# Gate and up by one level of Strassen's algorithm over both token halves, zero points taken off on VectorE, down over all inner columns in PSUM

## What was changed

The core's 1,024 tokens and the 2,048 contracted columns are each cut in two halves, and so is each block of 256 inner columns. Each of 64 jobs (32 blocks, gate and up in turn) then is a product of 2 x 2 blocks, done as seven block products of 8 matmuls each, in place of eight. The activation sums that the products need are made once, on VectorE, in the output projection, after its 13th tile. For each job VectorE takes 128 off the weights and forms the sums of weight blocks; ScalarE copies four of the seven products out of PSUM, VectorE makes six combinations and GpSimd two, each of 512 columns. The inner rows of all tokens are kept: 16 of 32 blocks in SBUF, 14 stored to HBM and read back ahead of down, two in a ring. Down runs once for all tokens, over all 64 inner blocks in eight PSUM banks, with 128 taken off its weights by VectorE. The matmuls with ones and with -128 are gone. The output projection's result plus the rows of x goes to HBM and is read back at the end; VectorE adds it, in place of ScalarE and GpSimd.

The diff, cut to its core (removed functions are those printed above):

```diff
+PRODUCTS = [(1, 4), (3, 0), (0, 3), (4, 2), (2, 1), (5, 5), (6, 6)]
...
+        for dst, f, t in ((self.bc[0], 0, 0), (self.bc[1], 1, 1), (self.x1u, 0, 1), (self.x2t, 1, 0)):
+            e.dma_start(out=dst[:, :], in_=d["xns"][:, 8 * f:8 * f + 8, t * 512:(t + 1) * 512]).then_inc(self.s_xl, 16)
         for n in range(32, 48):
             self.load_wo(e, n)
...
+        for j in range(2):
+            self.load_job(e, j)
         for n in range(48, 64):
             self.load_wo(e, n)
...
+        for j in range(2, NJ):
+            self.load_job(e, j)
+            if j >= 37 and j % 2:
+                self.spill_h(e, (j - 5) // 2)
+        self.load_job(e, NJ)
+        self.load_job(e, NJ + 1)
+        e.wait_ge(self.s_h, 64)
+        for q in range(2):
+            self.load_ds(e, q)
+        for p in range(28, 30):
+            e.wait_ge(self.s_hd[p % 2], 16 * 7)
+        e.wait_ge(self.s_m, 7 * NJ)
+        for i in range(14):
+            e.dma_start(out=self.hback[i][:, :], in_=d["hs"][i, :, :]).then_inc(self.s_hb, 16)
+        for k in range(2, 32):
+            self.load_job(e, NJ + k)
+            if k in (10, 18):
+                q = k // 8 + 1
+                e.wait_ge(self.s_dv, 8 * (q - 1))
+                self.load_ds(e, q)
+        for r in range(8):
+            e.wait_ge(self.s_st[r], 16 * 4)
...
+    def load_job(self, e, j):
+        if j >= 2:
+            e.wait_ge(self.s_pr, j - 1)
+        src = self.d["dwp"][j - NJ, :, :] if j >= NJ else self.d["ubp" if j % 2 else "gbp"][j // 2, :, :]
+        e.dma_start(out=self.wr[j % 2][:, :], in_=src).then_inc(self.s_lw[j % 2], 16)
+    def spill_h(self, e, p):
+        if p < 30:
+            e.wait_ge(self.s_h, 2 * p + 2)
+            e.dma_start(out=self.d["hs"][p - 16, :, :], in_=self.hring[p % 2][:, :]).then_inc(self.s_hd[p % 2], 16)
...
+            e.wait_ge(self.s_poa, i - 1)
...
-    def ffn_tensor(self, e):
...
-    def hsum_tensor(self, e, tg, ic):
...
+    def gate_tensor(self, e):
+        e.wait_ge(self.s_bc, 5)
+        e.wait_ge(self.s_poa, 32)
+        for j in range(NJ):
+            e.wait_ge(self.s_pr, j + 1)
+            for i, (w, b) in enumerate(PRODUCTS):
+                n = 7 * j + i
+                if n >= 8:
+                    self.taken_tensor(e, n - 8)
+                for c in range(8):
+                    m = e.matmul(self.bank[n % 8][:, :], self.wc[j % 2][:, w * 1024 + c * 128:w * 1024 + (c + 1) * 128],
+                                 self.bc[b][:, c * 512:(c + 1) * 512], start=(c == 0), stop=(c == 7))
+                m.then_inc(self.s_m, 1)
+    def taken_tensor(self, e, n):
+        j, i = n // 7, n % 7
+        if i in (0, 2, 5, 6):
+            e.wait_ge(self.s_sn, 4 * j + {0: 1, 2: 2, 5: 3, 6: 4}[i])
+        else:
+            e.wait_ge(self.s_c, 6 * j + {1: 4, 3: 3, 4: 6}[i])
+    def down_tensor(self, e):
+        for k in range(32):
+            q, kk = k // 8, k % 8
+            e.wait_ge(self.s_pr, NJ + k + 1)
+            if k == 0:
+                e.wait_ge(self.s_h, 32)
+            if k == 4:
+                e.wait_ge(self.s_hb, 16 * 14)
+            if k == 7:
+                e.wait_ge(self.s_h, 64)
+            for tb in range(8):
+                if kk == 0 and q:
+                    e.wait_ge(self.s_dv, 8 * (q - 1) + tb + 1)
+                elif kk == 0:
+                    self.taken_tensor(e, 7 * NJ - 8 + tb)
+                for i in range(8):
+                    m = e.matmul(self.bank[tb][:, :], self.inner(8 * kk + i, tb),
+                                 self.wc[k % 2][:, i * 512:(i + 1) * 512], start=(kk == 0 and i == 0),
+                                 stop=(kk == 7 and i == 7))
+                if kk == 7:
+                    m.then_inc(self.s_dt, 1)
+                elif tb == 7:
+                    m.then_inc(self.s_dk, 1)
+    def inner(self, block, tb):
+        p, o = block // 2, block % 2 * 1024 + tb * 128
+        rows = self.hres[p] if p < 16 else self.hback[p - 16] if p < 30 else self.hring[p % 2]
+        return rows[:, o:o + 128]
...
-    def ffn_vector(self, e):
...
+    def out_vector(self, e):
         e.tensor_scalar(self.r1p[:, 0:NTO], self.rstd[:, 0:NTO], 1.0, None, ALU.add)
         e.tensor_mul(self.nmr[:, 0:NTO], self.ngm[:, 0:NTO], self.rstd[:, 0:NTO]).then_inc(self.s_r1p, 1)
...
+        e.wait_ge(self.s_r1p, 1)
+        for i in range(32):
+            tb, r = LATE[i] % NTO, i % 6
+            e.wait_ge(self.s_xs[r], 16 * (i // 6 + 1))
+            self.vmark(e.tensor_scalar(self.xst[r][:, :], self.xst[r][:, :], self.r1p[:, tb:tb + 1],
+                                       self.nmr[:, tb:tb + 1], ALU.mult, ALU.add))
+            if 2 <= i < 8:
+                e.wait_ge(self.s_pp, i - 1)
+                e.wait_ge(self.s_vself, self.nv)
+                self.vmark(e.tensor_add(self.xst[r][:, :], self.xst[r][:, :], self.early[i - 2][:, :]))
+            e.wait_ge(self.s_po, i + 1)
+            e.wait_ge(self.s_vself, self.nv)
+            e.tensor_add(self.xst[r][:, :], self.po[i % 2][:, :], self.xst[r][:, :]).then_inc(self.s_poa, 1)
+            if i == 12:
+                self.rows_of_products(e)
+        self.prep_first(e, 0)
+        self.prep_second(e, 0)
+    def rows_of_products(self, e):
+        e.wait_ge(self.s_xl, 64)
+        x1t, x2u, x1u, x2t = self.bc[0], self.bc[1], self.x1u, self.x2t
+        for dst, one, two, op in ((2, x1t, x2u, ALU.add), (3, x1u, x2u, ALU.subtract), (4, x2t, x1t, ALU.subtract),
+                                  (5, x1t, x1u, ALU.add), (6, x2t, x2u, ALU.add)):
+            e.tensor_tensor(self.bc[dst][:, :], one[:, :], two[:, :], op).then_inc(self.s_bc, 1)
+    def prep_first(self, e, j):
+        wr, wc = self.wr[j % 2], self.wc[j % 2]
+        e.wait_ge(self.s_lw[j % 2], 16 * (j // 2 + 1))
+        if j == 0:
+            e.wait_ge(self.s_woc, 64)
+        elif j <= NJ + 1:
+            e.wait_ge(self.s_m, 7 * (j - 1))
+        elif (j - NJ) % 8 == 1:
+            e.wait_ge(self.s_dt, j - NJ - 1)
+        else:
+            k = j - NJ - 2
+            e.wait_ge(self.s_dk, k - k // 8 + 1)
+        if j >= NJ:
+            e.tensor_scalar(wc[:, 0:4096], wr[:, :], -128.0, None, ALU.add).then_inc(self.s_pr, 1)
+            return
+        self.vmark(e.tensor_scalar(wc[:, 0:2048], wr[:, 2048:4096], -128.0, None, ALU.add))
+        self.vmark(e.tensor_scalar(wr[:, 0:2048], wr[:, 0:2048], -128.0, None, ALU.add))
+        e.wait_ge(self.s_vself, self.nv)
+        e.tensor_add(wc[:, 2048:4096], wr[:, 0:2048], wc[:, 0:2048])
+    def prep_second(self, e, j):
+        wr, wc = self.wr[j % 2], self.wc[j % 2]
+        e.tensor_add(wc[:, 4096:5120], wc[:, 0:1024], wc[:, 1024:2048])
+        e.tensor_tensor(wc[:, 5120:6144], wr[:, 1024:2048], wc[:, 0:1024], ALU.subtract)
+        e.tensor_tensor(wc[:, 6144:7168], wr[:, 0:1024], wc[:, 1024:2048], ALU.subtract).then_inc(self.s_pr, 1)
+    def gate_vector(self, e):
+        for j in range(NJ):
+            p = j // 2
+            b, a, x = (self.bank[(7 * j + i) % 8] for i in (1, 3, 4))
+            dst = self.su if j % 2 else self.sg[p % 2]
+            c1t, c1u, c2t, c2u = (dst[:, 512 * i:512 * i + 512] for i in range(4))
+            self.prep_first(e, j + 1)
+            e.wait_ge(self.s_sn, 4 * j + 1)
+            e.wait_ge(self.s_m, 7 * j + 2)
+            if p >= 2 - j % 2:
+                e.wait_ge(self.s_h, 2 * p if j % 2 else 2 * p - 2)
+            e.tensor_add(c2t, b[:, :], self.sd[:, :]).then_inc(self.s_c, 1)
+            if j + 1 < NJ:
+                self.prep_second(e, j + 1)
+            e.wait_ge(self.s_sn, 4 * j + 2)
+            e.wait_ge(self.s_m, 7 * j + 4)
+            e.tensor_add(c2u, a[:, :], self.scg[:, :]).then_inc(self.s_c, 1)
+            e.tensor_add(c1t, a[:, :], self.sd[:, :]).then_inc(self.s_c, 1)
+            e.wait_ge(self.s_c, 6 * j + 2)
+            e.tensor_tensor(c2u, c2u, b[:, :], ALU.subtract).then_inc(self.s_c, 1)
+            e.wait_ge(self.s_m, 7 * j + 5)
+            e.tensor_add(c1u, x[:, :], self.scg[:, :]).then_inc(self.s_c, 1)
+            e.wait_ge(self.s_c, 6 * j + 3)
+            e.tensor_tensor(c1t, c1t, x[:, :], ALU.subtract).then_inc(self.s_c, 1)
+    def down_vector(self, e):
+        for k in range(32):
+            if k < 31:
+                self.prep_first(e, NJ + k + 1)
+            if k % 8 < 7:
+                continue
+            q = k // 8
+            e.wait_ge(self.s_ds[q % 2], 16 * (q // 2 + 1))
+            for tb in range(8):
+                n = 8 * q + tb
+                e.wait_ge(self.s_dt, n + 1)
+                if n >= 2:
+                    e.wait_ge(self.s_do, n - 1)
+                else:
+                    e.wait_ge(self.s_h, 64)
+                e.tensor_mul(self.dtmp[n % 2][:, :], self.bank[tb][:, :], self.dsc[q % 2][:, :]).then_inc(self.s_dv, 1)
+                e.wait_ge(self.s_dv, n + 1)
+                e.wait_ge(self.s_la[tb], 16 * (q + 1))
```

(223 more changed lines are left out.)

91 lines of the change are left out of this document (8 added, 83 removed).

## The program it belongs to

```python
xn = layernorm(x)                                   # x: (4, 2048, 2048)
Xn = layernorm(xn) * ln_w + ln_b
Q, K, V = split(Xn @ W_in)                          # 16 heads of 128, rotary on Q and K
attn = softmax(rope(Q) @ rope(K).T / sqrt(128)) @ V @ W_out + xn
g = xn @ ((gate_w - 128) * gate_scale[:, None]).T   # gate_w: (8192, 2048), integers 0 to 255
u = xn @ ((up_w   - 128) * up_scale[:, None]).T
h = silu(g) * u
ffn = h @ ((down_w - 128) * down_scale[:, None]).T  # down_w: (2048, 8192)
out = x + attn + ffn
```

## Baseline

| what | value |
|---|---|
| time, median of 3 runs | 2530.2 us (2519.89 to 2904.49) |
| time of the profiled execution | 2522.98 us |
| its span, slowest core | 2521.3 us |
| TensorE busy | 2376.8 us (94%) |
| VectorE busy | 754.1 us (30%) |
| ScalarE busy | 772.2 us (31%) |
| GpSimd busy | 536.8 us (21%) |
| mean granted TensorE clock of that core | 0.977 |

### Its profile

The page is one execution under the profiler, slowest core; times in us unless marked ns, Lnnn a source line. Parts: engine busy times, 40 slices in busy tenths (PEclk is TensorE's granted clock), DMA queues, the critical chain, the costliest instruction groups (busy, mean ns, idle before and its releaser), DMA issues.

```text
span 2521.3 us, 33658 instructions; the slowest of 8 cores (2508.3 to 2521.3 us)
## 1 busy us (share of the span) xinstructions
PE 2376.8 (94%) x11896; PEld 1179.1 (47%) x11896; DVE 754.1 (30%) x759; ACT 772.2 (31%) x1218; POOL 536.8 (21%) x475
## 2 busy tenths in 40 slices
PE   3899999999999968999999998999699999989996
PEld 2555564655646533444444443444244444434442
DVE  6747767677676765000000000111100000000111
ACT  5556566565665653121111110000011111110000
POOL 2233423334233041211111110000111111110000
PEclk8999999999999989999999998999899999999998
DMA  9732111321212063524333342555334343433553
GB/s 276 210 105 69 55 57 54 96 68 56 63 54 69 5 184 119 170 100 160 141 145 156 135 166 104 181 194 171 133 143 157 134 167 134 155 137 136 190 184 108
DMA packets 83232, 324.28 MB, mean 129 GB/s; under 512 B 9472, under 2 KB 13696, under 8 KB 60288
## 3 DMA queue, kind: packets, MB, share of 16 engines
q1 hardware_dynamic: 73856, 305.35, 35.1%
q10 hardware_dynamic: 9216, 16.78, 2.3%
HBM read 305.84 MB, written 16.25 MB: 128 GB/s over the span
## 4 chain that ended last, share of the span: by engine, by line
PE 90%; DMA 5%; DVE 2%; issue 1%; ACT 1%; POOL 1%; SPq 0%; ACTq 0%; DVEq 0%; POOLq 0%
PE bank L747 35%; PE bank L768 18%; PE bank L568 13%; PE bank L563 9%; PE bank L626 4%; PE bank L663 4%; PE bank L725 2%; DMA wof<-wop 2%; DMA xst<-xb 2%; PE bank L782 1%; PE bank L677 1%; PE bank L609 1%; PE bank L536 1%; DMA wstage<-dwp 1%; PE bank L690 1%
## 5 line engine op out<-in xcount | busy, mean ns | idle before, releaser
L747 PE MATMUL bank<-xnfm,wstage 128*128 128x512 bf16 x4096 | 909.8, 380 | 23.2 <-ACT sgp L1215 13.1
L747 PEld LDWEIGHTS bank<-xnfm,wstage 128*128 128x128 bf16 x4096 | 401.8, 98 | 510.8 <-issue 31.2
L768 PE MATMUL bank<-wstage,hfm 128*128 128x512 bf16 x2048 | 452.7, 382 | 15.1 <-DMA wstage<-dwp 15.1
L1181 ACT ACTIVATE ebig<-bank,biasc 128x512 bf16<-128x512 f32 x512 | 350.0, 686 | 291.9 <-PE bank L626 284.4
L568 PE MATMUL bank<-xn,wbf 128*128 128x512 bf16 x1536 | 382.7, 379 | 4.0 <-ACT xn L1131 2.7
L1283 POOL TENSOR_TENSOR hfm<-sgp,sup 128x512 bf16<-128x512 f32 x128 | 161.9, 1265 | 807.8 <-ACT sup L1218 807.8
L768 PEld LDWEIGHTS bank<-wstage,hfm 128*128 128x128 bf16 x2048 | 199.0, 98 | 260.7 <-issue 29.6
L990 DVE CAST hsr<-bank 1x512 bf16<-1x512 f32 x2 | 1.4, 678 | 995.8 <-PE bank L782 995.8
L1215 ACT ACTIVATE sgp<-bank,gsc_sb 128x512 f32<-128x512 f32 x128 | 87.9, 687 | 633.0 <-PE bank L747 353.2
L563 PE MATMUL bank<-wbf,xn 128*128 128x256 bf16 x2048 | 261.7, 274 | 0.0
L1308 POOL CAST wbf<-wf 128x512 bf16<-128x512 f32 x192 | 203.5, 1090 | 238.6 <-PE bank L563 153.3
(11 more groups left out here) (74 smaller groups left out, 1268.7 us busy)
## 6 DMA issues: line engine op xcount, KB each, us to landing
wstage<-gbp SPq DMA_DIRECT2D x64, 1024.0 KB, 5.1
wstage<-ubp SPq DMA_DIRECT2D x64, 1024.0 KB, 7.2
wstage<-dwp SPq DMA_DIRECT2D x32, 2048.0 KB, 8.8
wf<-wip SPq DMA_DIRECT2D x192, 256.0 KB, 3.7
xt<-xb SPq DMA_DIRECT2D x16, 1024.0 KB, 12.0
wof<-wop SPq DMA_DIRECT2D x64, 256.0 KB, 3.9
xst<-xb ACTq DMA_DIRECT2D x32, 256.0 KB, 6.2
out<-out_acc ACTq DMA_DIRECT2D x32, 256.0 KB, 4.4
```

Of the source, the lines that this page charges most:

```text
L747: m = e.matmul(dst[:, :], src[:, c * 256 + i2 * 128:c * 256 + i2 * 128 + 128], self.xnfm[:, c * 1024 + tg * 512:c * 1024 + tg * 512 + 512] ...
L768: m = e.matmul(self.pd[tb][:, :], self.hfm[:, (pc * 16 + i) * 512 + tb * 128:(pc * 16 + i) * 512 + tb * 128 + 128], self.dw2[par][:, i * 5 ...
L1181: e.activation(self.ebig[:, kb * 512:kb * 512 + 512], self.psc[n % 2][:, :], AF.Exp, bias=self.biasc[g % 2][:, hh:hh + 1], scale=SCALE).th ...
```

## Timing with the edit

The kernel now needs 5.9% less time.

The changed kernel takes 2378.71 us (median of 4 runs, 2373.07 to 2383.47), the kernel before 2530.66 us. The ratio is 0.9412, with a 95% interval of 0.9373 to 0.9451: faster by 5.9%. The medians are over all runs; the ratios, here and in the experiments, leave out runs in which the cores of one die had a lower clock, as in the one of the four runs of the kernel before that took 2904.49 us.

The account below looks back on a forecast made before the run. The prediction took TensorE to be the limit in gate and up. Its terms summed as 2523 - 138 - 23 - 15 + 30 = 2377 us, given as 2380 us, range 2345 to 2450.

Parts of the forecast that it names:

- A matmul's price: Gate and up: 640 fewer matmuls, column sums included, at 0.216 us each, 138 us less.
- VectorE fits under TensorE: Gate and up jobs: VectorE's passes take 9.9 us if 16-bit operands halve them, hidden under TensorE's 12.1 us.
- the rival that forecast about 2600 us: Gate and up: passes at float32 durations, VectorE sets 15.6 us a job, 224 us more; chance of slower 0.10.
- The seams: Between the two token halves: one pass removes the seam and most of 23.2 us idle TensorE; 23 us less.
- The end: After the last matmuls: only one scaling, one addition and one store remain, about 8 us; 15 us less.
- What was added: On the path: activation sums, preparing first weights, 7.3 MB of inner rows read back ahead of down weights; 30 us allowed.

## Review

### Why the prediction was right, and which of its terms were not

**The main cause.** The kernel is 5.9% faster mainly because gate and up need 3,584 matmuls in place of 4,096 and TensorE runs them without a gap. With eight block products put back and the single pass, the zero points on VectorE and the new down kept, the kernel took 2480.8 us, 0.9832 of the time before against 0.9412: seven products are worth some 106 us of about 149, and TensorE's work in the gate stage alone went from 775.6 to 885.9 us. The rest of the change gains 1.7%.

**A matmul's price (right).** The prediction took 0.216 us for each of 640 matmuls that go, 138 us. In the changed kernel a product costs 775.6 / 3,584 = 0.2164 us at a granted clock of 1.00, the 2.4 GHz level. The 32 matmuls with -128, not counted in the 640, add 7 us.

**VectorE fits under TensorE (right, with little to spare).** The prediction saw that VectorE's passes would set the job at 15.6 us if they ran at the float32 durations, and hide at about 9.9 us if purely 16-bit operands halved them. VectorE was busy 681 of 775 us, 10.6 us a job, and TensorE needed 12.1. Three more passes a job made the kernel about 130 us slower than the change, with TensorE waiting 92.0 us for weights: the room is about 1.5 us a job, and the rival that forecast about 2600 us, with VectorE setting the job, had the right next limit. The halving came out only for passes that GpSimd left alone: of 1,024 columns with two 16-bit inputs 0.68 us, of 2,048 columns 1.23 with two inputs and 0.68 with one. On average the six weight passes of a job took 7.4 us by their durations, where the forecast had 5.7 and the passes at their shortest add up to 4.6; the rest is waiting for GpSimd, which the forecast did not price. The Trainium skill, page "VectorE: DVE Perf Modes", section "What auto-detection actually checks", says that all-16-bit operands engage faster modes; the trace agrees, with 0.68 us against 1.23 for float32, each the shortest pass of 1,024 columns with two inputs.

**The seams (mis-sized).** A seam is a place where one stage or one half of the tokens hands over to the next and TensorE waits. "Most of its 23.2 us of idle TensorE" counted one row, the gate matmuls' own waits. Down and the column sums had their own (15.1 and 4.2 us), and behind the waits TensorE ran slower. At 0.216 us each, the 6,304 matmuls of gate, up and down before need 1361.7 of 1419.8 us, and the 5,632 after 1216.5 of 1239.4: 58 us beyond streaming became 23, of which 20.3 are the new wait in down. By the same count, 52 of the 58 us lie in three places: 27 between the two halves (128 matmuls in 55 us), near the forecast, and 13 and 12 where gate hands over to down in either half (98 matmuls in 34 us, 108 in 35), which the forecast left out. A window around the middle seam of the kernel before shows the slow clock (start and end, length, then busy us of TensorE matmul, weight load, VectorE, ScalarE and GpSimd, then the granted clock, the DMA share and GB/s):

```profile
1784.00:1814.00 30.00, 16.44 (x65) 6.89 (x66) 4.50 (x6) 1.15 (x2) 0.00 (x0) 0.78 0.63 221
```

**The end (nearly right).** 15 us were forecast, 18.7 measured: the span now ends 4.5 us after the last matmul.

**What was added (mis-sized, the other way).** "I allow 30 us" for activation sums, first weights and the inner rows that come back. It was 55.8 us in the output projection and 20.3 us in down, 76 together. The three items that it named took some 35 us of that, close to the forecast: about 9 for the activation sums, 5.3 for the first weights, 20.3 for the third block of down weights, issued behind 7.3 MB of inner rows. What the step put at nothing is that the projection's result now goes to HBM and the x rows come in during this stage, on the DMA engines that bring the output weights. With those loads and stores left out the stage took 126.5 us in place of 162.7, the output weights landed 4.3 us after their issue in place of 7.5, and TensorE's wait for them was gone, as was VectorE's wait of 21.8 us for x rows: 36 us of the stage.

The errors nearly cancel: 35 us too little gained at the seams, 7 for the matmuls with -128 and 4 at the end, against 46 us too little added. That is why 2380 us met 2378.7 so closely. The 138 us of matmuls were sound; the closeness of the total was luck.

### What to carry to other kernels

Where TensorE streams without gaps, a matmul removed is worth its distance to the next one, and one level of Strassen pays as long as VectorE's added work per job stays under the shortened job: count it at the rates of 16-bit passes, and add the time for which GpSimd's work beside it will hold it up. When results move out of SBUF to make room, cost the stage in which the stores and reloads run, in bytes on the DMA engines, and look at what else must arrive in that stage. A seam is worth more than its idle row: add the waits of all groups at it, and the slow clock behind them.

### What the runs showed of the hardware

VectorE and GpSimd hold up each other's SBUF work. One stretch of the changed kernel's gate stage, VectorE first and then GpSimd (start us, us, engine, line, instruction):

```profile
1409.66 0.68 DVE L1061 TENSOR_TENSOR sg<-bank,sd 128x512 f32<-128x512 f32 x1
1410.26 2.23 DVE L1045 TENSOR_TENSOR wc<-wc 128x1024 bf16<-128x1024 bf16 x1
1412.42 2.83 DVE L1046 TENSOR_TENSOR wc<-wr,wc 128x1024 bf16<-128x1024 bf16 x1
1415.17 0.68 DVE L1047 TENSOR_TENSOR wc<-wr,wc 128x1024 bf16<-128x1024 bf16 x1
```

```profile
1408.61 6.09 POOL L1417 TENSOR_TENSOR hres<-sg,su 128x1024 bf16<-128x1024 f32 x2
```

While GpSimd multiplies twice (1408.6 to 1411.9 and 1411.9 to 1414.7), the passes with two SBUF inputs take 2.23 and 2.83 us; the same pass right after takes 0.68. The stretch is a hard one: L1046 met the multiplication in one job of 64 and took 0.68 us in the other 63. The combination that reads one operand from PSUM (L1061) takes its usual 0.68 beside the multiplication, as in all 61 jobs in which it met GpSimd.

The passes wait for a turn, by these times, and do not run slowly: the first ends 0.55 us after the first multiplication, the second 0.55 us after the second. The whole stage shows the same. All 60 passes of L1045 that started inside a GpSimd instruction ended 0.5 to 0.6 us after it (29 of them started so near its end that they lost nothing), and all 62 of the pass of 2,048 columns with two inputs (L1041) ended 1.1 us after it. That is why three more passes a job did not collide three times as much: what GpSimd held up was then the added passes and no longer the old ones. GpSimd pays as well: 3.04 us on average a multiplication here, 2.51 with eight products, where VectorE makes no weight sums, and about 2.35 at its shortest in either kernel.

The Trainium skill, page "SBUF — State Buffer", section "Who interferes with whom", says that a VectorE instruction with two SBUF inputs contends with a GpSimd instruction that reads SBUF, and one with at most one, outside the two-port modes, does not; these rows agree.

The one-input passes are hit too. With three more of them a job added, 38 of the 192 ran with GpSimd idle and took 0.69 us; the other 154 took 1.56 to 2.66, and the mean was 1.58. With eight products, where VectorE made only two such passes a job, they took 0.69 on average. So a pass priced by its shortest duration was more than doubled by its neighbour on GpSimd.
